# A graph layer with a mixture of experts: possibly empty expert tiles moved into the middle of a chunk, eight token slots, Gram matmuls beside the transposes

## The chip, the core and the metric

The kernel runs on one core of one Trainium2 chip. The core's engines run side by side, each through its own list of instructions in order: TensorE (PE in the profile; PEld is its weight load), VectorE (DVE), ScalarE (ACT), GpSimd (POOL) and SyncE (SP). They meet through semaphores. The metric is the device time of one execution in microseconds (us), lower is better. About 0.5% is what a measurement of this kernel can tell from no change.

## The reference

3125 nodes of 256 numbers go through a layer norm, then a graph convolution over 53125 edges plus a linear attention, then a second layer norm and a mixture of 8 experts, of which each node uses 2:

```python
xn = _layernorm(x)
# graph: msgs = edge_weight * xn[src]; agg = segment_sum(msgs, dst)
#        gnn  = relu(((1 + eps) * xn + agg) @ w1 + b1) @ w2 + b2
# mix:   q, k, v = heads(xn @ Wq.T + bq), ...; p = k^T v / 3125; mix = (q p) @ Wfc.T + bfc
x = x + gnn + mix
# ffn:   xn2 = layernorm(x) * gamma + beta; logits = xn2 @ Wr + br
#        top 2 experts, softmax over the two;  y = sum_e w_e * (gelu(xn2 @ W1[e] + b1[e]) @ W2[e] + b2[e])
x = x + ffn
```

`dst` is sorted. Everything is float32.

## The kernel before

**Node tiles and chunks.** A node tile is 125 nodes, and there are 25. `BLOCKS = (7, 8, 4, 3, 3)` cuts them into five blocks. A block is loaded and normalised as one, and later it is one chunk of the expert stage.

**Start.** SP loads the blocks; DVE and ACT normalise them (`xn`); SP stores the rows to HBM (`xn_rows`), where POOL gathers them from. PE transposes `xn` in pairs of node tiles (L1283), and ACT copies each pair out of PSUM twice, as `xnT` and as the start of `aggT`. Between certain pairs PE has a step of the edge preparation (`edges(0)` to `edges(3)`, L1259 to L1269), and DVE's counterpart waits for it inside DVE's list: DVE's `edges(3)` (from L960) waits for PE's L1266, and only behind it does DVE normalise the last block (`normalise(4)`). POOL's first gather waits until all five blocks are stored.

**Rounds.** The edges make 104 groups of 512, and two groups make a round: 52 rounds. For round n POOL issues 8 indirect gathers of 128 rows (L703) into a ring slot, DVE makes 8 weighted one-hots (L997), PE multiplies (L1363), ACT copies the result, PE transposes it (`settle`, L1370), and DVE adds it into `aggT` (L1016). POOL gathers two rounds ahead (`LEAD`). The ring has 2 slots, and from round `RA = 14` it has 5, because three lie in `xnT`, which is free once all 25 `mixrow` steps are done.

**Gram and mix.** PE forms `xn^T xn` (L1291, `gram`) and the column sums of `xn` (L1292, a matmul against ones) for each block, then ten small `mix` steps that fold the attention into one 256 x 256 matrix, then 25 `mixrow` products.

**Expert chunks.** When the rounds that touch a chunk's nodes are settled (`READY`), PE and DVE run `z` (L1403), `route` (y tiles L1411, transposes L1429, logits L1438, ranks L1446), and `table` (L1482), which sorts the chunk's 2 x 125 x n (node, expert) pairs into expert tiles of 128. A chunk of n node tiles has `MT` such tiles, of which `MIN_TILES` are surely used, and the others only if the counts need them. The tiles of a chunk are numbered with the surely used ones first.

**One expert tile k.** POOL gathers 128 token rows into `ue` (L734, `GA = 3` tiles ahead, `S4 = 4` slots, so that the gather of k+3 waits until PE has transposed tile k-1); SP loads the expert's first weights, 512 KB, into `w1s` (4 slots); PE does the first layer of k (L1508, 16 matmul instructions), the transposes of k+1 (L1495) and the second layer of k-1 (L1521); DVE evacuates the transposes (L1202) and the output (L1212, `ye`, two buffers); ACT does the gelu (L888) and stores `ye` to `y_rows`. For a tile that may be empty PE reads a flag: where it is unset, its matmuls are left out, and only the semaphores are raised; the gather, the evacuations, the gelu and the store still run.

**End.** `fetch` gathers for each node its two rows of `y_rows` (L760), `back` adds them on DVE (L1234), and SP stores the rows.

**Order.** Three lists that are the same for all engines set it: `PREFIX` (rounds with Gram and mix steps), `EARLY` (rounds mixed with `mixrow`, routing and tiles) and `TAIL`. If a flag computed from `dst` says that a chunk would be touched too late, `LATE` replaces `EARLY`. At the first table the list before reads Route 0,2, Round 19, Table 0, Round 20, then the first gathers of chunk 0 (`row`). At the end of a chunk the loads (`weights`) and gathers (`row`) of the next chunk's first three tiles stand between its last tiles, then `head`, the next chunk's first transposes.

## Time and profile before

| | us |
|---|---|
| median of 3 runs | 870.01 (869.19 to 874.13) |
| the profiled execution | 873.8 |
| its span, first to last instruction | 872.0 |
| PE busy | 616.0 (71%) |
| POOL busy | 529.7 (61%) |
| DVE / ACT busy | 365.0 / 190.6 |
| mean granted TensorE clock | 0.846 of full |

All rows further down come from that one execution; its times count from the span's start. A timeline row gives the start, the time from the first start to the last end of the merged instructions, the engine, the line, the tiles as out<-in, the count, and in brackets how long the engine had been idle before and what ended that. "issue" means that nothing the profile shows was waited for. A busy share is a mean over stages with different limits, so it is read stage by stage.

### The profile page before, as it was taken

What the parts mean: (1) busy time and instruction counts of PE and PEld (TensorE: products, weight loads), DVE (VectorE), ACT (ScalarE), POOL (GpSimd) and SP (SyncE); (2) the same over time, 40 slices, a digit from 0 to 9 for tenths busy, and PEclk for the clock granted to TensorE, in tenths of its full rate; (3) what the DMA queues carried; (4) which work ended last, traced back from release to release, by engine and by line L of the source; (5) the groups of instructions that cost most, each with busy time, mean ns of one, the idle gap of its engine ahead of it and who ended that gap; (6) DMA issues with size and microseconds to landing.
All of it is one profiled execution on the core that took longest, in us unless ns stands there. A gap on an engine that the chain in (4) does not pass through costs nothing.

```text
span 872.0 us, 13387 instructions
## 1 busy us (share of the span) xinstructions
PE 616.0 (71%) x3491; PEld 464.4 (53%) x3492; DVE 365.0 (42%) x1358; ACT 190.6 (22%) x514; POOL 529.7 (61%) x576
## 2 busy tenths in 40 slices
PE   1599675863765677676976789996679945784970
PEld 1345342751353355455664569875568734674860
DVE  5611225532156343232347334455434542442672
ACT  1920110000110121111131212332223322422230
POOL 1163777776777777777776357677637617762402
PEclk9999896985775697788978789999879976987995
DMA  7551338333343674555374467846565625755762
GB/s 208 166 176 54 97 108 296 105 107 96 103 147 100 199 212 137 166 165 172 104 238 106 139 209 242 252 143 197 156 200 165 182 86 171 248 154 170 217 187 85
DMA packets 71268, 140.97 MB, mean 162 GB/s; under 512 B 13924, under 2 KB 33568, under 8 KB 70673
## 3 DMA queue, kind: packets, MB, share of 16 engines
q0 software_dynamic: 26448, 72.26, 28.9%
q1 hardware_dynamic: 32344, 56.48, 21.0%
q10 hardware_dynamic: 12384, 11.15, 3.8%
q8 instruction: 41, 0.67, 0.3%
q14 instruction: 51, 0.42, 0.2%
HBM read 119.09 MB, written 20.74 MB: 160 GB/s over the span
## 4 chain that ended last, share of the span: by engine, by line
PE 40%; POOL 27%; issue 12%; DVE 8%; DMA 5%; ACT 4%; PEldq 1%; ACTq 1%; SPq 1%; DVEq 1%; POOLq 0%; PEld 0%
POOL ring L703 16%; PE bank L1508 12%; PE bank L1521 11%; POOL xnT L703 10%; PE bank L1363 5%; PE bank L1291 3%; PE bank L1403 2%; DMA shared<-in_W 2%; PE bank L1495 2%; PE bank L1292 2%; PE bank L1411 1%; POOL ue L734 1%; DMA y_rows<-ye 1%; DVE onehot L997 1%; ACT xnT L778 1%
## 5 line engine op out<-in xcount | busy, mean ns | idle before, releaser
L703 POOL DMA_INDIRECT ring<-xn_rows,srct x240 | 227.9, 949 | 124.9 <-issue 73.9
L703 POOL DMA_INDIRECT xnT<-xn_rows,srct x176 | 169.8, 965 | 53.7 <-issue 53.7
L997 DVE TENSOR_SCALAR onehot<-iotaP,rel,wt 128x64 f32<-128x64 f32 x416 | 99.1, 334 | 221.0 <-PE bank L1363 221.0
L1508 PE MATMUL bank<-xfTe,shared 128*128 128x128 f32 x1104 | 150.0, 294 | 15.3 <-DVE xfTe L1202 10.9
L1508 PEld LDWEIGHTS bank<-xfTe,shared 128*128 128x128 f32 x1104 | 145.1, 209 | 19.6 <-DVE xfTe L1202 13.0
L734 POOL DMA_INDIRECT ue<-u_rows,tok_all x85 | 80.9, 952 | 105.9 <-PE bank L1495 77.5
L1521 PE MATMUL bank<-w2e,hT 128*128 x552 | 135.9, 391 | 9.8 <-ACT hT L888 5.3
L888 ACT ACTIVATE hT<-bank,b1T 128x128 f32<-128x128 f32 x340 | 97.4, 368 | 192.0 <-PE bank L1508 163.4
L1363 PE MATMUL bank<-ring,onehot 128*64 128x256 f32 x480 | 78.7, 485 | 58.6 <-DMA ring<-xn_rows,srct 54.9
L1521 PEld LDWEIGHTS bank<-w2e,hT 128*128 128x128 f32 x552 | 102.5, 196 | 24.3 <-issue 12.2
L1202 DVE TENSOR_SCALAR xfTe<-bank,gammaT,betaT 128x128 f32<-128x128 f32 x170 | 61.7, 404 | 65.9 <-PE bank L1495 64.0
L821 ACT ACTIVATE agg_rows<-bank 128x256 f32<-128x256 f32 x52 | 20.0, 385 | 315.3 <-PE bank L1363 315.3
L1363 PEld LDWEIGHTS bank<-ring,onehot 128*64 128x64 f32 x480 | 40.1, 171 | 88.7 <-DMA ring<-xn_rows,srct 59.7
L1212 DVE TENSOR_TENSOR ye<-bank,b2e 128x256 f32<-128x256 f32 x85 | 36.0, 424 | 108.9 <-PE bank L1521 74.7
L1363 PE MATMUL bank<-xnT,onehot 128*64 128x256 f32 x352 | 59.2, 495 | 15.9 <-DMA xnT<-xn_rows,srct 15.7
L1495 PE MATMUL bank<-ident,ue 128*128 128x128 f32 x148 | 30.9, 294 | 38.7 <-DMA ue<-u_rows,tok_all 19.0
L1363 PEld LDWEIGHTS bank<-xnT,onehot 128*64 128x64 f32 x352 | 29.8, 173 | 39.8 <-DMA xnT<-xn_rows,srct 17.3
L760 POOL DMA_INDIRECT ring<-y_rows,backi x26 | 24.7, 948 | 30.9 <-DMA y_rows<-ye 20.3
L1495 PEld LDWEIGHTS bank<-ident,ue 128*128 128x128 f32 x148 | 19.8, 152 | 41.1 <-issue 41.1
L1016 DVE TENSOR_TENSOR aggT<-aggT,bank 128x128 f32 x104 | 29.5, 284 | 19.5 <-issue 12.1
L1283 PE MATMUL bank<-ident,shared 125*128 125x125 f32 x50 | 13.4, 428 | 31.3 <-ACT shared L790 19.0
L760 POOL DMA_INDIRECT xnT<-y_rows,backi x24 | 22.8, 950 | 16.6 <-issue 16.6
(182 smaller groups left out, 575.4 us busy)
## 6 DMA issues: line engine op xcount, KB each, us to landing
shared<-in_W SPq DMA_DIRECT2D x69, 512.0 KB
y_rows<-ye ACTq DMA_DIRECT2D x85, 128.0 KB
w2e<-in_W SPq DMA_DIRECT2D x1, 4096.0 KB, 16.9
ring<-xn_rows,srct POOLq DMA_INDIRECT x240
xnT<-xn_rows,srct POOLq DMA_INDIRECT x176
out<-xres SPq DMA_DIRECT2D x25, 112.0 KB
ue<-u_rows,tok_all POOLq DMA_INDIRECT x85
b2e<-in_b SPq DMA_DIRECT2D x1, 1024.0 KB
```

What stands on the lines that cost most here:

```text
L703: pool.indirect_dma_start(out=msg_at(r * RT + j), out_offset=None, in_=xn_rows, in_offset=bass.IndirectOffsetOnAxis(ap=at(j), axis=0)).the ...
L734: pool.indirect_dma_start(out=ue[:, k % S4, :], out_offset=None, in_=u_rows[chunk_of(k)], in_offset=bass.IndirectOffsetOnAxis(ap=at, axis= ...
L760: pool.indirect_dma_start(out=msg_at(2 * s + a), out_offset=None, in_=y_rows[c], in_offset=bass.IndirectOffsetOnAxis(ap=backi[:, a, t:t + ...
L888: ins = act.activation(hT[:, k % 2, m, :], bank[1 + k % 2][:, m * P:(m + 1) * P], ACT.Gelu, bias=b1T[:, bass.ds(e * HC + m, 1)])
L997: ins = dve.tensor_scalar(onehot[:, k % 2 * RT + j, :], iotaP[0:LANES, 0:W], rel_flat[:, bass.ds(t + j, 1)], wt[:, bass.ds(t + j, 1)], ALU ...
L1016: dve.tensor_tensor(window, window, turned[:, :, h, :], ALU.add).then_inc(group_added, 1)
L1202: ins = dve.tensor_scalar(xfTe[:, k % 2, c, :], bank[0][:, c * P:(c + 1) * P], gammaT[:, c:c + 1], betaT[:, c:c + 1], ALU.mult, ALU.add)
L1212: dve.tensor_tensor(ye[:, k % 2, :], bank[3][:, 0:D], b2e[:, bass.ds(e, 1), :].rearrange("p a d -> p (a d)"), ALU.add).then_inc(ye_ready, 1)
L1363: ins = pe.matmul(bank[6 + b][h * W:(h + 1) * W, 0:D], onehot[:, b * RT + h * G + j, :], msg_at(r * RT + h * G + j), start=(j == 0), stop= ...
L1495: ins = pe.transpose(bank[0][:, c * P:(c + 1) * P], ue[:, k % S4, c * P:(c + 1) * P], ident[:])
L1508: ins = pe.matmul(bank[1 + k % 2][:, m * P:(m + 1) * P], w1s[:, k % S4, c, m * P:(m + 1) * P], xfTe[:, k % 2, c, :], start=(c == 0), stop= ...
L1521: ins = pe.matmul(bank[3][:, 0:D], hT[:, k % 2, m, :], w2e[:, bass.ds(e, 1), m, :].rearrange("p a d -> p (a d)"), start=(m == 0), stop=(m ...
```

## The change

- `BLOCKS` becomes (7, 7, 4, 4, 3): the chunks have 21, 21, 15, 15 and 13 expert tiles (before 21, 23, 15, 13, 13), of which 14, 14, 8, 8 and 6 are sure (before 14, 16, 8, 6, 6). `READY` becomes 32, 60, 76, 94 groups (before 32, 64, 82, 94).
- `IDS` orders a chunk's tiles as sure ones, then the possibly empty ones, then the last `LAST_TILES = 6` sure ones. `iotaM`, from which the tables are made, and the row of `y_rows` that a tile is stored to follow this order.
- `ue` has `UE = 8` slots and POOL gathers `GA = 4` tiles ahead, so that the gather of k+4 waits for the transposes of tile k-4. The first four gathers of a chunk stand right behind its `table`; the weights stay three tiles ahead.
- `EARLY` leaves 6 tiles of a chunk to its end (`KEEP` was 10) and has fewer tiles between the routing steps. In `TAIL` the routing of chunk 4 begins at once, and the tiles of chunk 3 stand between its steps.
- Gram of the first three blocks (18 node tiles) is issued right behind each transposed pair, in front of the edge steps that follow; `PREFIX` keeps blocks 3 and 4. It has 7 rounds (before 8), and `RA` is 12.
- The column sums come from one DVE reduction over `xnT`, and `mix` 4 transposes the other way round.
- The one-hot of lanes in `table` compares two bf16 tiles (`iotaB`, `lanef`). `trin` moves into `xnT`. The loop form of tiles (`tiles`) in `LATE` is unrolled.

```diff
-BLOCKS = (7, 8, 4, 3, 3)
+BLOCKS = (7, 7, 4, 4, 3)
-RA = 14
+RA = 12
+UE = 8
+LAST_TILES = 6
+MIN_TILES = [-(-2 * n * TP // P) for n in COUNTED]
+IDS = [list(range(low - LAST_TILES)) + list(range(low, m)) + list(range(low - LAST_TILES, low)) for low, m in zip(MIN_TILES, MT)]
...
-        ue = sb("ue", [P, S4, D])
+        ue = sb("ue", [P, UE, D])
...
-        GA, WA = 3, 3
+        GA, WA = 4, 3
+        EARLY_GRAM = 3
...
-        for b in range(NB):
-            PREFIX += [("group", b), ("gram", b)]
-        for n in range(1, MIX_STEPS + 1):
-            PREFIX += [("group", NB + n - 1), ("mix", n)]
+        for b in range(EARLY_GRAM, NB):
+            PREFIX += [("round", b - EARLY_GRAM), ("gram", b)]
+        R0 = NB - EARLY_GRAM
+        for n in range(1, MIX_STEPS + 1, 2):
+            PREFIX += [("round", R0), ("mix", n), ("mix", n + 1)]
+            R0 += 1
...
             z, y, unit, logits, ranks, table = routing(c)
             some(left)
             out.append(z)
             some(fill)
             out.extend((y, unit))
-            some(left, fill, left)
+            some(left, fill)
             out.append(logits)
-            some(left, fill)
+            some(fill)
             out.append(ranks)
             some(left, fill)
-            out.append(table)
+            out += [table] + first_rows(c)
             some(fill)
-            return out + ahead(c, left)
+            return out
...
+        TAIL = [z, y, unit] + with_weights(NCH - 2, over) + [("head", NCH - 2)] + tiles[:2] + [logits] + tiles[2:4] + [ranks] + tiles[4:sure + 1]
+        TAIL += [table] + first_rows(NCH - 1) + with_weights(NCH - 1, tiles[sure + 1:]) + [("head", NCH - 1)]
...
+            def gather_tokens(k):
+                wait_from(pool, ueT_psum, k - UE + 1)
+                pool.indirect_dma_start(out=ue[:, k % UE, :], out_offset=None, in_=u_rows[chunk_of(k)],
+                                        in_offset=bass.IndirectOffsetOnAxis(ap=tok_all[:, k:k + 1], axis=0)).then_inc(ue_in[k % UE], 16)
...
+            def gram_of(b):
+                if b == NB - 1:
+                    dve.wait_ge(xnT_ready, len(PAIRS))
+                    dve.tensor_reduce(s_col, xnT[:], AX_X, ALU.add).then_inc(s_ready, 1)
...
-                    dve.tensor_tensor(lane_hot_all[:, 0:2 * n, :], iotaP[0:TP, :].unsqueeze(1).broadcast_to([TP, 2 * n, P]),
+                    dve.tensor_tensor(lane_hot_all[:, 0:2 * n, :], iotaB[0:TP, :].unsqueeze(1).broadcast_to([TP, 2 * n, P]),
                                       lanef_all[:, 0:2 * n].unsqueeze(2).broadcast_to([TP, 2 * n, P]), ALU.is_equal)
...
+            def gram_tiles(t0, t1):
+                for t in range(t0, t1):
+                    for m in range(KC):
+                        ins = pe.matmul(bank[2 + m][:, 0:D], xn[:, t, m * P:(m + 1) * P], xn[:, t, :], start=(t == 0), stop=(t == NT - 1))
+                return ins
+
             for n, (t0, nt) in enumerate(PAIRS):
                 if n in (2, 4, 7, 9):
                     edges((2, 4, 7, 9).index(n))
...
                 ins.then_inc(xnT_psum, 1)
+                if t0 < TILE0[EARLY_GRAM]:
+                    gram_tiles(t0, t0 + nt)
...
                 with pe.If(this == 0):
-                    steps(q, k, used=False)
...
+                    first_layer(k, used=False)
+                    u_transposes(k + 1, used=is_sure(k + 1))
+                    if not first:
+                        if is_sure(k - 1):
+                            second_layer(k - 1)
+                        else:
+                            second_if_used(k - 1)
```

Counted in the lists that the code builds: before, Round 20 stands between Table 0 and the chunk's first gather, and 39 rounds and the tokens of tiles 0 to 20 are gathered ahead of chunk 1's first token; after, 36 rounds and the same tokens.

## Rows read from the trace of the kernel before

**Rows 1.** Windows: stretch: us, PE PEld DVE ACT POOL busy, PEclk, DMA share, GB/s
```profile
40.40:277.00 236.60, 170.73 (x778) 105.57 (x777) 82.49 (x325) 27.69 (x58) 167.04 (x176) 0.82 0.43 130
277.00:481.00 204.00, 142.76 (x829) 106.79 (x831) 85.71 (x338) 35.17 (x97) 150.79 (x157) 0.81 0.55 163
481.00:847.00 366.00, 290.74 (x1837) 242.94 (x1837) 166.01 (x587) 104.63 (x318) 202.45 (x212) 0.89 0.62 185
...
540.00:560.00 20.00, 20.00 (x142) 17.87 (x142) 7.63 (x24) 6.10 (x21) 12.52 (x14) 1.00 0.84 257
```
**Rows 2.** Timeline of POOL: first gather, round 16, chunk 0, chunk 1, the last fetch
```profile
40.36 1.11 POOL L703 DMA_INDIRECT ring<-xn_rows,srct  x1 [35.82 <-DMA xn_rows<-shared]
...
217.15 0.95 POOL L703 DMA_INDIRECT xnT<-xn_rows,srct  x1 [0.30 <-issue]
...
289.18 0.95 POOL L734 DMA_INDIRECT ue<-u_rows,tok_all  x1 [0.30 <-issue]
...
487.88 0.95 POOL L734 DMA_INDIRECT ue<-u_rows,tok_all  x1 [12.23 <-PE bank L1495]
...
855.33 0.95 POOL L760 DMA_INDIRECT ring<-y_rows,backi  x1 [20.35 <-DMA y_rows<-ye]
```
**Rows 3.** Waits: engine, tile, line <- who ended it: total us, times, longest
```profile
POOL ue L734 <- PE bank L1495: 77.5, 21, 15.9
...
POOL ring L703 <- PE bank L1363: 15.1, 3, 11.2
```
**Rows 4.** Timeline of PE: tables 0 and 1, z of chunk 1, chunk boundary, last matmul
```profile
284.37 0.67 PE L1482 MATMUL bank<-tile_val,turn_region 125*128 125x42 bf16 x14 [8.77 <-DVE tile_val L1178]
...
412.90 3.65 PE L1403 MATMUL bank<-aggT,gw 128*128 128x500 f32 x8
...
480.18 0.79 PE L1482 MATMUL bank<-tile_val,turn_region 125*128 125x46 bf16 x16 [9.10 <-DVE tile_val L1178]
...
490.66 1.89 PE L1521 MATMUL bank<-w2e,hT 128*128 x8
...
504.33 0.66 PE L1495 MATMUL bank<-ident,ue 128*128 128x128 f32 x2 [6.77 <-DMA shared<-in_W]
...
844.88 1.99 PE L1521 MATMUL bank<-w2e,hT 128*128 x8 [1.99 <-ACT hT L888]
```
**Rows 5.** Timeline of PE at the start: an edge step, transposes, Gram tiles, a column-sum matmul
```profile
34.07 0.60 PE L1266 MATMUL bank<-w2e,ones 104*128 104x104 f32 x2
...
46.05 1.51 PE L1283 MATMUL bank<-ident,shared 125*128 125x125 f32 x6 [0.73 <-ACT aggT L779]
47.35 1.92 PE L1291 MATMUL bank<-shared 125*128 125x256 f32 x4
...
51.78 0.59 PE L1292 MATMUL bank<-shared,ones 125*1 125x256 f32 x2
52.30 1.13 PE L1291 MATMUL bank<-shared 125*128 125x256 f32 x4
```
**Rows 6.** Timeline of DVE: its step behind PE's L1266
```profile
34.71 0.25 DVE L960 CAST basei<-bank 1x104 int32<-1x104 f32 x1 [3.50 <-PE bank L1266]
```
**Rows 7.** Lines by form, DVE: the lane one-hot of seven node tiles, busy and mean ns
```profile
L1170 DVE TENSOR_TENSOR turn_region<-iotaP,lanef 125x1792 bf16<-125x1792 f32 x1 | 2.0, 2026 | 0.0
```
**Rows 8.** The page's costliest groups: the first layer of all used tiles
```profile
L1508 PE MATMUL bank<-xfTe,shared 128*128 128x128 f32 x1104 | 150.0, 294 | 15.3 <-DVE xfTe L1202 10.9
```
**Rows 9.** Timeline of PE: first layers of three tiles, a round before the third
```profile
525.49 1.95 PE L1508 MATMUL bank<-xfTe,shared 128*128 128x128 f32 x16
...
529.22 1.95 PE L1508 MATMUL bank<-xfTe,shared 128*128 128x128 f32 x16
...
535.20 1.95 PE L1508 MATMUL bank<-xfTe,shared 128*128 128x128 f32 x16
```
**Rows 10.** Timeline of DVE: an output evacuation behind an empty tile's store
```profile
503.55 0.42 DVE L1212 TENSOR_TENSOR ye<-bank,b2e 128x256 f32<-128x256 f32 x1 [3.83 <-DMA y_rows<-ye]
```

More of the change, by code:

```diff
@@ L469, in build @@
         turns = (NR - LEAD - R1) // (2 * DEEP)
-        LATE = [("mixrow", t) for t in range(G0 - NB - MIX_STEPS, NT)]
+        LATE = [("mixrow", t) for t in range(NT)]
         for n in range(R0, R1):
@@ L477, in build @@
         for c in range(NCH - 1):
-            LATE += routing(c) + ahead(c, [])
+            LATE += routing(c) + first_rows(c)
             if c < NCH - 2:
-                LATE += tiles(c)
-        done = MT[NCH - 2] - len(left)
-        LATE += [("tile", n) for n in range(T0[NCH - 2], T0[NCH - 2] + done)]
-        fetches = [("fetch", t) for t in range(min(FR, FIRST[NCH - 2]))]
-        fetched, added = len(fetches), 0
-        TAIL = phase(NCH - 1, [], left) + [("tile", n) for n in range(T0[NCH - 1], T0[NCH])]
@@ L487, in build @@
[L487 to L499 removed]
+                LATE += with_weights(c, []) + [("head", c)] + [("tile", n, True) for n in range(T0[c], T0[c + 1] - (len(over) if c == NCH - 3 else 0))]
@@ new lines, in build @@
+        z, y, unit, logits, ranks, table = routing(NCH - 1)
+        tiles = [("tile", n) for n in range(T0[NCH - 2], T0[NCH - 1])]
+        sure = len(tiles) - LAST_TILES
+        TAIL = [z, y, unit] + with_weights(NCH - 2, over) + [("head", NCH - 2)] + tiles[:2] + [logits] + tiles[2:4] + [ranks] + tiles[4:sure + 1]
+        TAIL += [table] + first_rows(NCH - 1) + with_weights(NCH - 1, tiles[sure + 1:]) + [("head", NCH - 1)]
+        at, fetched = 0, 0
+        for item in list(TAIL):
+            at += 1
+            for _ in range({"z": 2, "route": 2, "tile": 1}.get(item[0], 0)):
+                if fetched < FIRST[NCH - 2] and (item[0] != "tile" or item[1] >= T0[NCH - 2]):
@@ L500, in build @@
                     TAIL.insert(at, ("fetch", fetched))
                     at, fetched = at + 1, fetched + 1
+        added = 0
+        for n in range(T0[NCH - 1], T0[NCH]):
+            TAIL.append(("tile", n))
+            for _ in range(2):
+                if fetched < FIRST[NCH - 1] and fetched < added + FR:
+                    TAIL.append(("fetch", fetched))
+                    fetched += 1
+                if added < fetched - 2:
+                    TAIL.append(("back", added))
+                    added += 1
@@ L512, in run @@
             for kind, *a in items:
-                if kind == "tiles":
-                    _, i0, turns = a
-                    with eng.Fori(0, turns) as q:
-                        for k in range(S4):
-                            do["tile"](q, i0 + k)
-                elif kind == "rounds":
+                if kind == "rounds":
                     r0, turns = a
```

296 lines of the change are left out of this document (123 added, 173 removed).

## Prediction

> **What bounds the kernel now.** The table of windows comes first [rows 1]. From 40 to 481 us POOL is busy 167.0 of 236.6 and 150.8 of 204.0 us. The reader should not take that for idle time: each gather runs 0.95 us and the next starts 0.30 us behind it [rows 2], so a gather costs 1.25 us, and 176 + 157 of them take 417 of those 441 us. POOL has no pause there, while PE is busy 71%. From 481 to 847 us it is the other way round: POOL's 212 instructions fill 265 of 366 us, and PE is busy 291. Behind 847 nothing runs on PE. The waits then say how the two hold each other up [rows 3]: POOL waited 77.5 us in 21 places for PE's token transposes (the token slots), and 15.1 us in 3 places, all at the start, for PE's round matmuls (the two ring slots). The timeline of PE shows what the second regime loses [rows 4]: 9.10 us for DVE's table at 480.18, and a hole at a chunk's end up to 504.33. So the sum has three parts: POOL's queue up to table 1, PE's list from there to its last matmul, and the tail.
>
> **Gram beside the transposes, column sums on DVE.** Removed are 25 column-sum steps on PE of 0.52 us each (51.78 to 52.30, [rows 5]), and 18 of 25 Gram tiles leave the stretch in which the first rounds wait for PE. Of the 7 that stay (1.1 us each) four stand behind round 0 and three behind round 1, and a round's 8 gathers take 10.0 us, so POOL's three waits go: 15.1 us, less the 0.30 that each gather has anyway, is 14.2 us gained. What hides the mix steps is that same 10.0 us per round; the reduction on DVE has 6250 elements per partition, by proportion to 1792 in 2.03 us [rows 7] about 7 us, once, and nothing needs it until mix 4 two rounds later, so I take 0 for it; without that cover it costs up to 7.
>
> The moved Gram tiles stand in front of the edge steps, though, and there it costs. PE's L1266 starts at 34.07 [rows 5]; DVE had waited 3.50 us for it [rows 6], and only behind it normalises the last block, for whose stored rows POOL's first gather at 40.36 waits [rows 2]. In front of L1266 there will be 13 Gram tiles, 26 transposes and two smaller steps, from PE's start at about 18.5. At the low level a Gram tile takes 1.9 us and six transposes take 1.5; at 52 us, after PE had run without a gap from 46, a Gram tile takes 1.1 [rows 5]. If PE rises likewise: two tiles at 1.75, eleven at 1.06, transposes 4.4, edge steps 1.6, together 21.2, so L1266 at 39.7, 5.6 us late. If it never rises: 13 x 1.75 + 7.2 + 2.5 gives 51, 17 late. If it all fell into today's gaps, 0. I take 5.6, because the new list has no gap in which PE could fall back; 0 and 17 stay for the range. The Trainium skill ("TensorE: Matmul & The Clock Gate", Part 1) says that the throttled state is the default and that activity lifts it; rows 5 agree, Gram's first tile taking 1.92 us and the third 1.13, and by that rule the sum is the one with 5.6.
>
> So POOL starts at 46.0 instead of 40.36.
>
> **Tokens right behind the table.** 22 rounds (220.6 us) and the odd 2 us bring POOL to table 0 at 268.6. Before, the table's matmul ended at 285.0, 68 us after round 15's last gather (217.15, [rows 2, 4]); the chain between is all DVE, ACT and slow PE steps, and nothing in it waits for a later gather. After, round 15 is gathered at 208.4, so the table comes at 277. Before, one more round stood in between, and POOL came at 289.18 and did not wait [rows 2]; after, POOL stands 8 us with only tokens left to issue. Net at this point: token 0 goes out at 277 with one round fewer done, so only 2 us are won of the 14.2.
>
> **Up to table 1.** Blocks of 7 and READY 60 let chunk 1's routing begin two rounds earlier, and 36 rounds are gathered ahead of it, not 39. From token 0 of chunk 0 that is 14 rounds and 21 tokens, 133 gathers or 167 us: POOL is there at 444. PE: round 29 is gathered 78 gathers after 277, at 375; that round and three tiles, two of them empty, take about 12 us; from z of chunk 1 to its table were 68 us (412.90 to 481, [rows 4]), less two tiles of 3.73 (525.49 to 529.22, [rows 9]) and one node tile of about 2.5 (an estimate from z's 3.65 us for four): table at 445. Both agree, so there is no wait, and POOL's 12.23 us there [rows 2] are gone. PE passes table 1 at 444 instead of 480, 36 us earlier.
>
> **From table 1 to the last matmul.** Before: 480.2 to 846.9 [rows 4], 366.7 us. PE had then 16 rounds, 53 used tiles and 10 node tiles ahead; after, it has 18, 54 and 11. (69 of 85 tiles are used, 1104 instructions at 16 each [rows 8]; counted from the reference's routing they are 18, 20, 11, 10, 10 per chunk before and 18, 18, 11, 12, 10 after.) A round among tiles adds 5.98 - 3.73 = 2.25 [rows 9]: +4.5 + 3.7 + 2.5 = 10.7.
> The empty tiles: from the end of the last first layer to the next chunk's head took 13.7 us, 490.66 to 504.33 [rows 4], of which two second layers are 3.5, so three empty tiles and the drain cost 10.2; four such ends lie in this stretch, 41 us. They are slow because each still stores its output, there are two `ye` buffers, and the evacuation waits for the store before last (3.83, [rows 10]). In the middle the chain is the same, but a second layer and the next transposes lie beside it, and the drain falls to a gelu. The bounds are 0 and 10.2 per chunk; I take 5 for the three (one store less the work beside it) and 2.5 for the drain. That is 4 x 7.5, and 5 more for chunk 4, whose empty tiles used to come after the last matmul: 35, a gain of 6.
> Eight slots: POOL's 77.5 us of waits become lead, worth to PE only where PE now waits for a token or starts slowly after a hole. Between 0 and 20; I take 10. All 242 gathers left need 303 us, less than PE's list. The other waits for tables stay: the same tile and round stand in front of them.
> Sum: 366.7 + 10.7 - 6 - 10 = 361, so the last matmul ends at 805.
>
> **The bf16 lane compare.** 1792 elements take 2.03 us [rows 7]. If halved, 1 us on each of five tables; if not, 0. I take 0, since the second operand repeats one element 128 times and no row of before shows such an operand run faster in 2-byte form; the 5 stay in the range. The Trainium skill ("Vector Engine (DVE) Microarchitecture Reference", 5.1) reports that an operation with such an operand of 2-byte elements ran in its slowest mode; no row before shows it, and by it the sum is this one too.
>
> **Tail.** From 846.9 to 872.0, 25.1 us; the first of the last fetches goes out at 855.33 [rows 2], behind the stores of three empty tiles. After, a used tile comes last: its evacuation and one store, about 5, in place of 8.4. So 21.7, and the span ends at 827. The profiled execution lay 1.8 above its span and 3.8 above the median: 827 + 1.8 - 3.8 = **825**. LN, mixrow (seven per round in place of five, about 7 us in a round of 10), and the unrolled `LATE` are taken at 0.
>
> **Rivals.**
> - PE stays at the low level among the transposes: POOL starts 11 us later still and is the bound up to table 1: 836. For it, the transposes of before run slowly throughout; against it, their gaps are gone. 0.12.
> - Empty tiles cost in the middle what they cost at the end (10.2 in place of 5, five chunks, +26) and POOL, with no round left to issue behind `table`, stands as at table 0 at two more of them without PE having lead (+7): 858. For it, the store wait of rows 10 is untouched. 0.16.
> - Slower than before: the transfers. With five tiles per round, PE's cycle of 21 us needs 5 x 768 KB and a round's 1 MB, 4.9 MB or 233 GB/s, over some 300 us; today that holds for 60. 540 to 560 shows 257 GB/s at a share of 0.84 [rows 1]. If weights, gathers and stores together sustain less than 233, weights come late and every tile waits; at 200 the cycle is 24.5, 50 us more: 875. It decides the sign below about 203 GB/s. 0.08.
> - Better: the empty tiles hide wholly (-25): 800. 0.10.
> - It does not do what it says: a chunk read too early would send all engines through `LATE`. Counted from `dst`, group 60 starts at node 1810, past 1749, and the others likewise, so no: 0.
>
> **How the numbers follow.** The forecast, 825, has 0.54; its own range is 812 to 845. The five cases leave out 875 and the far end of 800, so the range is 800 to 860. 0.5% is what a measurement can tell here. Faster by more holds in the forecast, the first, the fourth and most of the second: 0.87; within, 0.05; slower 0.08.
>
> **What would show it.** First gather at 46 and no wait for round matmuls up to 100; POOL standing about 8 us at the first token and not at chunk 1's; PE's table 1 at 444; no hole of 10 us at a chunk's end, and about 5 around each group of empty tiles; POOL's wait for L1495 well below 77.5; 22 us from the last matmul to the end. Wrong if table 1 comes after 455, if weights end PE's waits, or if the holes only move.

## The result: 0.8% faster, where 5% was forecast

The changed kernel takes 866.7 us against 874.7 (medians of 20 runs each): a ratio of 0.992, 95% interval 0.9897 to 0.9944. The forecast was 825 us in a range of 800 to 860, so the sign was right and the size was not. The profiled execution spans 860.9 us, against 872.0 before and 827 in the forecast's sum. In the changed kernel the gathers are at L689, the token gathers at L711, the tables' list matmuls at L1460, token transposes at L1472, first and second layers at L1484 and L1496, the edge step that was L1266 at L1240.

Where along the span did it part from the forecast? The start of each table's first list matmul on PE, the end of the last matmul and the span (us) tell it; two kernels of the experiments below stand beside them. Each row is one execution, and the changed kernel's lay 4 us under its median (862.6 and 866.7), so differences of a few us between rows are not settled.

| | table 0 | table 1 | table 2 | table 3 | table 4 | last matmul | span |
|---|---|---|---|---|---|---|---|
| before | 284.4 | 480.2 | 612.1 | 703.8 | 766.5 | 846.9 | 872.0 |
| forecast | 277 | 445 | | | | 805 | 827 |
| changed | 273.4 | 446.3 | 567.0 | 677.8 | 763.3 | 842.0 | 860.9 |
| changed, tokens behind a round | 272.6 | 440.1 | 561.7 | 660.5 | 747.8 | 827.1 | 845.9 |
| before, sums on VectorE only | 269.7 | 465.3 | 599.9 | 688.8 | 751.2 | 831.4 | 856.5 |

Up to table 1 the forecast holds to 2 us, in part by luck: POOL began 2.0 us late, table 0 came 3.6 us early, and POOL then stood 6.7 us at table 1, which the forecast did not have. From the last matmul to the end it was 19 us, not 22. All 34 us that are missing lie between table 1 and the last matmul: 395.7 us instead of 361. The windows by stage, of the changed kernel (columns as in [rows 1], which they answer):

```profile
446.00:842.00 396.00, 310.51 (x1923) 254.72 (x1923) 173.12 (x618) 105.25 (x320) 223.78 (x236) 0.90 0.59 180
...
446.00:567.00 121.00, 103.15 (x681) 84.68 (x681) 57.04 (x215) 33.04 (x102) 80.44 (x85) 0.94 0.65 199
567.00:678.00 111.00, 83.84 (x517) 63.77 (x517) 50.13 (x199) 26.57 (x79) 74.78 (x79) 0.87 0.57 169
678.00:764.00 86.00, 60.01 (x338) 48.97 (x335) 28.30 (x110) 23.83 (x66) 47.30 (x50) 0.86 0.56 170
764.00:842.00 78.00, 63.51 (x398) 57.30 (x396) 37.66 (x97) 21.81 (x73) 21.25 (x22) 0.93 0.59 178
```

Behind table 1 PE idles 85.5 us (396.0 less 310.5); before it idled 75.3 (366.0 less 290.7, [rows 1]), and the forecast had it at some 60 (361 less 290.7 and the 10.7 of added work). So 26 of the missing 34 us are idle time of PE and 9 are busy time. Of the four stages below the dots the second and third, table 2 to table 4, have the lowest busy share and granted clock. Now POOL's timeline, the changed kernel: its first gather, the first token gather of each chunk and the first of the last fetches; it answers [rows 2].

```profile
48.00 1.10 POOL L689 DMA_INDIRECT ring<-xn_rows,srct  x1 [42.60 <-DMA xn_rows<-shared]
...
274.85 0.94 POOL L711 DMA_INDIRECT ue<-u_rows,tok_all  x1 [6.80 <-DVE tok_all L1165]
...
447.68 0.94 POOL L711 DMA_INDIRECT ue<-u_rows,tok_all  x1 [6.70 <-DVE tok_all L1165]
...
568.22 0.94 POOL L711 DMA_INDIRECT ue<-u_rows,tok_all  x1 [14.46 <-DVE tok_all L1165]
...
679.04 0.94 POOL L711 DMA_INDIRECT ue<-u_rows,tok_all  x1 [12.28 <-DVE tok_all L1165]
...
764.52 0.94 POOL L711 DMA_INDIRECT ue<-u_rows,tok_all  x1 [21.86 <-DVE tok_all L1165]
...
844.61 0.94 POOL L737 DMA_INDIRECT ring<-y_rows,backi  x1 [33.17 <-DMA y_rows<-ye]
```

POOL stands at all five tables. The waits view of the changed kernel has it in one line, which takes the place of the 77.5 us of [rows 3]; behind it, PE's tables, which answer [rows 4]:

```profile
POOL ue L711 <- DVE tok_all L1165: 62.1, 5, 21.9
```

```profile
273.45 0.67 PE L1460 MATMUL bank<-tile_val,turn_region 125*128 125x42 bf16 x14 [8.37 <-DVE tile_val L1155]
...
446.28 0.67 PE L1460 MATMUL bank<-tile_val,turn_region 125*128 125x42 bf16 x14 [8.62 <-DVE tile_val L1155]
...
839.98 1.99 PE L1496 MATMUL bank<-w2e,hT 128*128 x8 [1.54 <-DVE ye L1187]
```

What POOL's wait does is seen one stage later. From 568.22 to 666.8 POOL issues 79 gathers without a gap (98.6 us at 1.25), then waits 12.28 for the next table: gathers and wait are the whole stage of 110.8 us. PE meanwhile, in the changed kernel's timeline at chunk 2's four empty tiles:

```profile
612.05 1.99 PE L1496 MATMUL bank<-w2e,hT 128*128 x8 [1.54 <-ACT hT L860]
613.97 1.95 PE L1341 MATMUL bank<-xnT,onehot 128*64 128x256 f32 x16
615.85 0.44 PE L1348 MATMUL bank<-ident,agg_rows 128*128 128x128 f32 x2
626.95 0.66 PE L1472 MATMUL bank<-ident,ue 128*128 128x128 f32 x2 [10.67 <-issue]
...
634.06 0.41 PE L1472 MATMUL bank<-ident,ue 128*128 128x128 f32 x2 [2.15 <-DMA ue<-u_rows,tok_all]
635.43 6.66 PE L1381 MATMUL bank<-aggT,gw 128*128 128x500 f32 x8 [0.96 <-issue]
```

The tokens for which it waits were issued late, by POOL in the changed kernel at:

```profile
618.25 0.95 POOL L711 DMA_INDIRECT ue<-u_rows,tok_all  x1 [0.30 <-issue]
619.50 0.95 POOL L711 DMA_INDIRECT ue<-u_rows,tok_all  x1 [0.30 <-issue]
```

They belong to the last empty tile and to the used tile behind it. PE's row says only "issue", but a token gather of this kernel takes 3.9 us from issue to landing (the median), so the first landed at about 622.2, an estimate. VectorE's evacuation for that empty tile waited for PE's sequencer and started at 624.17:

```profile
624.17 0.73 DVE L1178 TENSOR_SCALAR xfTe<-bank,gammaT,betaT 128x128 f32<-128x128 f32 x2 [4.33 <-PEq L1469]
```

An empty tile waits for its token gather like any other, so a late POOL is paid in the group of empties. Run e2 below tests this reading.

### The profile page after: what moved, and what is told of

The parts are those of the page before. It is cut to its first block, busy times and chain, and to the rows that moved or that the text cites. A ratio compares the mean times of both kernels' runs of the same rounds, so it can differ in the third digit from the quotient of the medians.

```text
span 860.9 us, 13156 instructions
## 1 busy us (share of the span) xinstructions
PE 600.7 (70%) x3441; PEld 463.2 (54%) x3441; DVE 371.4 (43%) x1360; ACT 191.2 (22%) x512; POOL 526.6 (61%) x585
## 3 DMA queue, kind: packets, MB, share of 16 engines
q0 software_dynamic: 26448, 72.26, 29.5%
## 4 chain that ended last, share of the span: by engine, by line
PE 34%; POOL 31%; issue 14%; DVE 9%; DMA 5%; ACT 3%; PEld 1%; DVEq 1%; PEldq 1%; SPq 1%; ACTq 0%; POOLq 0%
POOL ring L689 19%; PE bank L1484 11%; POOL xnT L689 10%; PE bank L1496 9%; PE bank L1341 4%; PE bank L1381 2%; POOL ue L711 2%; PE bank L1389 2%; PE bank L1472 1%; PE bank L1249 1%; DMA ue<-u_rows,tok_all 1%; DVE onehot L969 1%; DMA y_rows<-ye 1%; PE bank L1416 1%; DMA xres<-in_x 1%
## 5 line engine op out<-in xcount | busy, mean ns | idle before, releaser
L689 POOL DMA_INDIRECT ring<-xn_rows,srct x224 | 212.2, 947 | 110.5 <-issue 67.9
L689 POOL DMA_INDIRECT xnT<-xn_rows,srct x192 | 181.8, 947 | 58.5 <-issue 58.2
L1484 PE MATMUL bank<-xfTe,shared 128*128 128x128 f32 x1104 | 146.7, 290 | 13.4 <-DVE xfTe L1178 10.1
L1484 PEld LDWEIGHTS bank<-xfTe,shared 128*128 128x128 f32 x1104 | 141.9, 205 | 18.3 <-DVE xfTe L1178 16.1
L1496 PE MATMUL bank<-w2e,hT 128*128 x552 | 137.0, 393 | 17.4 <-DVE ye L1187 8.3
L711 POOL DMA_INDIRECT ue<-u_rows,tok_all x85 | 80.6, 948 | 87.5 <-DVE tok_all L1165 62.1
L1496 PEld LDWEIGHTS bank<-w2e,hT 128*128 128x128 f32 x552 | 102.6, 196 | 33.8 <-issue 22.0
L1341 PE MATMUL bank<-ring,onehot 128*64 128x256 f32 x448 | 73.6, 486 | 48.7 <-DMA ring<-xn_rows,srct 48.7
L1178 DVE TENSOR_SCALAR xfTe<-bank,gammaT,betaT 128x128 f32<-128x128 f32 x170 | 61.7, 404 | 89.5 <-PE bank L1472 84.8
L1341 PEld LDWEIGHTS bank<-ring,onehot 128*64 128x64 f32 x448 | 37.1, 172 | 78.0 <-DMA ring<-xn_rows,srct 52.8
L1341 PE MATMUL bank<-xnT,onehot 128*64 128x256 f32 x384 | 61.9, 478 | 21.3 <-DMA xnT<-xn_rows,srct 18.4
L1472 PE MATMUL bank<-ident,ue 128*128 128x128 f32 x148 | 30.8, 292 | 40.6 <-DMA ue<-u_rows,tok_all 20.0
L1341 PEld LDWEIGHTS bank<-xnT,onehot 128*64 128x64 f32 x384 | 31.7, 169 | 44.5 <-DMA xnT<-xn_rows,srct 20.0
L1472 PEld LDWEIGHTS bank<-ident,ue 128*128 128x128 f32 x148 | 19.7, 151 | 43.6 <-issue 39.4
L988 DVE TENSOR_TENSOR aggT<-aggT,bank 128x128 f32 x104 | 29.6, 284 | 20.5 <-issue 8.1
L1381 PE MATMUL bank<-aggT,gw 128*128 128x500 f32 (+1 forms) x56 | 29.0, 673 | 10.8 <-DVE aggT L988 7.0
```

Source lines behind the costliest of these rows:

```text
L689: pool.indirect_dma_start(out=msg_at(r * RT + j), out_offset=None, in_=xn_rows, in_offset=bass.IndirectOffsetOnAxis(ap=at(j), axis=0)).the ...
L711: pool.indirect_dma_start(out=ue[:, k % UE, :], out_offset=None, in_=u_rows[chunk_of(k)], in_offset=bass.IndirectOffsetOnAxis(ap=tok_all[: ...
L1178: ins = dve.tensor_scalar(xfTe[:, k % 2, c, :], bank[0][:, c * P:(c + 1) * P], gammaT[:, c:c + 1], betaT[:, c:c + 1], ALU.mult, ALU.add)
L1341: ins = pe.matmul(bank[6 + b][h * W:(h + 1) * W, 0:D], onehot[:, b * RT + h * G + j, :], msg_at(r * RT + h * G + j), start=(j == 0), stop= ...
L1381: ins = pe.matmul(bank[4 + m][:, 0:nt * TP], gw1[:, k, m * P:(m + 1) * P], aggT[:, k, cols], start=(k == 0), stop=(k == KC - 1))
L1472: ins = pe.transpose(bank[0][:, c * P:(c + 1) * P], ue[:, k % UE, c * P:(c + 1) * P], ident[:])
```

## Theories and experiments

**Theory C**: the first four token gathers stand right behind the table, at the head of POOL's queue; the 62 us that POOL stands there are lost to the rounds and tokens behind them, and PE pays between tables 2 and 3. **Rival A**: PE's own list sets the pace, and empty tiles cost in the middle what they cost at the end. Each run below is timed beside the kernel before; ratios are against it, with 95% intervals.

**e1: the empties in front of the last tile.**

```diff
-IDS = [list(range(low - LAST_TILES)) + list(range(low, m)) + list(range(low - LAST_TILES, low)) for low, m in zip(MIN_TILES, MT)]
+LAST_SURE = 1
+IDS = [list(range(low - LAST_SURE)) + list(range(low, m)) + list(range(low - LAST_SURE, low)) for low, m in zip(MIN_TILES, MT)]
...
```

> The changed kernel with the possibly empty tiles of each chunk right in front of its last tile, in place of six tiles ahead of it. Theory A (an empty tile costs in the middle what it costs at the end, since its store, its gelu and its two evacuations stand in the same chain, and the holes only move): 864 to 871 us, no difference that can be told from the changed kernel's 867. The prediction's step (the move is worth 6 us in the chunks behind table 1 and 5 more in the last): 872 to 880. Rival B (in the middle the empties are worse, since VectorE makes one-hots for the rounds between them and their tokens come late): 855 to 862.

Measured: 883.0 us, 1.0114 (1.0072 to 1.0156), 16 us slower than the changed kernel. Theory A falls: the place six tiles ahead is worth 16 us against the one in front of the last tile, more than the 6 us behind table 1 and the 3 in the tail that the prediction gave the move. The kernel before had the empties behind the last tile, one place further; that place was not run in the changed kernel. By the tables' times the loss comes some 5 us at a time, in four of five stages: table 1 at 452.0 (446.3), table 2 at 577.2, table 3 at 688.2, table 4 at 779.1, span 882.7.

**e2: the first tokens behind the round that follows the table.**

```diff
-            out += [table] + first_rows(c)
+            out.append(table)
             some(fill)
-            return out
+            return out + first_rows(c)
```

> The changed kernel with the first four token gathers of a chunk behind the round that follows its table, as the kernel before had one round between them, in place of right behind the table. Theory C (POOL's 62 us of waits for the table are lost issue time, and tokens and rounds between tables 2 and 3 come late for it; the 10.7 us hole at 627 is such a one): POOL's wait for the table falls below 30 us, the hole at chunk 2's empty tiles is 4 to 6 us shorter, 855 to 862 us. Rival A (from table 1 on PE's own list with its holes sets the pace, POOL's waits are only its slack): the waits fall all the same, 864 to 870 us.

Measured: 850.3 us, 0.9743 (0.9703 to 0.9782). One line moved, and 16 us are gained, twice what the whole change brought. Only POOL's list has these gathers, so no other engine's order changes. POOL's timeline of this kernel at tables 2 and 3, and PE's at the same four empty tiles:

```profile
562.94 0.94 POOL L711 DMA_INDIRECT ue<-u_rows,tok_all  x1 [5.01 <-DVE tok_all L1165]
...
661.78 0.94 POOL L711 DMA_INDIRECT ue<-u_rows,tok_all  x1 [10.36 <-DVE tok_all L1165]
```

```profile
617.23 0.66 PE L1472 MATMUL bank<-ident,ue 128*128 128x128 f32 x2 [6.16 <-DVE ye L1187]
```

At table 2 POOL stands 5.0 us instead of 14.5, and not at all at tables 0 and 1; the hole shrinks from 10.67 to 6.16 and ends on an evacuation, no longer on a token. The table of times above shows the two places of the gain: 6.2 us up to table 1, and 12 between table 2 and table 3 (98.8 us in place of 110.8). Theory C holds, though not to its numbers: POOL's wait for tables fell from 62.1 to 37.2 us, not below 30 (table 4 keeps 21.8 of them), and the time is 5 us under its range.

**e3: empty tiles not stored** (their rows, which nothing reads, are filled once from a constant).

```diff
+                def store():
+                    act.wait_ge(prefilled, (chunk_of(k) + 1) * 32)
+                    act.dma_start(y_rows[chunk_of(k)][at:at + P, :], ye[:, k % 2, :]).then_inc(y_stored[k % 2], 16)
...
+                    if_used(act, k, store, lambda: act.sem_inc(y_stored[k % 2], 16))
```

> The changed kernel, but an empty tile's output is not stored: its rows, which no token reads, are filled once from a constant tile during the rounds (two transfers per chunk, some 4.5 MB in all). Gelu, both evacuations and the waits stay. Theory A1 (of an empty tile's price the two-buffer store wait is most): the four groups of empty tiles behind table 1 shrink from some 5.7, 15.8, 5 and 8 us to under half, 848 to 856 us. Rival A2 (the price is the chain gelu, evacuation, semaphore and branch on PE, and the store lies beside it): 862 to 868 us.

Measured: 872.6 us, 0.9992 (0.9962 to 1.0021), slower by 0.7%. In its timeline the group of four still has its hole:

```profile
631.65 0.66 PE L1487 MATMUL bank<-ident,ue 128*128 128x128 f32 x2 [9.75 <-issue]
```

So the store, which the prediction put first in an empty tile's price, is not what PE waits for there. That does not clear the store where tokens come in time: this kernel's tokens are late, and in e2's the hole ends on an output evacuation at 616.01, which itself had waited 0.87 us for a store. Why e3 became slower (4.5 MB more to write, or a branch more on ScalarE) was not separated.

**e4: four slots, three tokens ahead, the rows behind the leftover tiles as before.**

```diff
-UE = 8
+UE = 4
...
-        GA, WA = 4, 3
+        GA, WA = 3, 3
...
-            return [("row", c, j) for j in range(GA)]
+            return []
...
-                    out.append(("weights", c, j))
+                    out += [("weights", c, j), ("row", c, j)]
```

> The changed kernel with four token slots, three tokens ahead, and a chunk's first tokens beside its first weights behind the leftover tiles, as before. Theory A (PE waited for tokens hardly at all, so eight slots buy POOL's lead and nothing else): POOL waits some 75 us for the token transposes again, no wait for the table to speak of, 862 to 870 us. The prediction's step (slots are worth 10 us to PE): 873 to 880. Rival C (the early tokens behind the table cost more than the slots bring): 855 to 862.

Measured: 870.3 us, 0.9974 (0.9949 to 0.9998), 0.3 us above theory A's range; POOL waits 61.7 us for the token transposes again. Against the changed kernel it is 4 us slower, against e2 20. So slots and lead are worth little while the first tokens stand right behind the table, and more once a round stands between. The next four runs therefore start from e2's kernel, 850 us.

**f1: Gram around the rounds again** (`EARLY_GRAM` 0 and the old order of the first rounds), the sums still on VectorE.

```diff
-        for b in range(EARLY_GRAM, NB):
-            PREFIX += [("round", b - EARLY_GRAM), ("gram", b)]
-        R0 = NB - EARLY_GRAM
+        PREFIX += [("gram", 0), ("round", 0), ("gram", 1), ("gram", 2), ("round", 1), ("gram", 3), ("gram", 4)]
+        R0 = 2
```

> The kernel with the first tokens behind the round that follows the table (850 us), and Gram out of the transposes again: all 25 tiles around the first three rounds, as before; the column sums stay on VectorE. By the prediction's step (14.2 us of POOL waits against a start 5.6 us later, and POOL the bound up to table 1) it is 7 to 10 us slower: POOL starts near 41, waits some 15 us for round matmuls, 857 to 861 us. Rival G (the crowded start, 6.4 us later than before, and the DVE steps behind it cost what the waits bring): 846 to 853. Rival G2 (the Gram move is where the forecast went, and undoing it gains): 836 to 843.

Measured: 845.3 us, 0.9666 (0.9632 to 0.9699), 5 us faster. None of the three expectations had it quite, but the sign is against the prediction's step: POOL starts early again, and still doesn't wait for round matmuls (0.3 us up to 110). POOL's timeline of f1:

```profile
40.39 1.10 POOL L688 DMA_INDIRECT ring<-xn_rows,srct  x1 [34.98 <-DMA xn_rows<-shared]
```

The two profiled executions end together (845.6 and 845.9): f1 is 6.4 us ahead at table 1, 4.5 at table 3, and level at table 4. The 5 us rest on the medians.

**f2: node blocks as before**, with seven slots, which is what fits beside them.

```diff
-BLOCKS = (7, 7, 4, 4, 3)
+BLOCKS = (7, 8, 4, 3, 3)
...
-UE = 8
+UE = 7
```

> The same 850 us kernel with node blocks 7 8 4 3 3 again (seven token slots, since eight do not fit beside the larger blocks). The prediction took the blocks for a shift of work across table 1, worth little themselves: 847 to 856 us. Rival D (with 7 7 4 4 3, 18 rounds instead of 16 and one used tile more lie behind table 1, in the part where PE is the bound, and two of the chunks' groups of empty tiles change): undoing it gains, 835 to 845. Rival E (table 1 comes 36 us later and chunk 2's routing lacks rounds to hide it): 858 to 868.

Measured: 866.7 us, 0.992 (0.9896 to 0.9943). Rival E: the blocks are worth 16 us in this kernel, the eighth slot's share among them, which was not separated. Table 1 comes 25.6 us later, and only 8 of them come back behind it.

**f3: the empties in front of the last tile**, e1's edit.

> The same 850 us kernel with the possibly empty tiles right in front of each chunk's last tile. In the changed kernel this cost 16 us. If that is the price of the place itself (a drained pipe at each of five chunk ends): 863 to 870 us again. If it came from POOL's late tokens, which the round behind the table has mended: 851 to 857.

Measured: 868.2 us, 0.9939 (0.9913 to 0.9965), 18 us slower. The price belongs to the place.

**f4: five slots, three tokens ahead.**

```diff
-UE = 8
+UE = 5
...
-        GA, WA = 4, 3
+        GA, WA = 3, 3
```

> The same 850 us kernel with five token slots and three tokens ahead in place of eight and four. The prediction's step (the slots are worth 10 us to PE): 858 to 863 us. If they are worth what lies between this kernel and the one with four slots and the rows behind the leftover tiles: 868 to 873. If PE waited for tokens hardly at all and the place of the rows did it: 848 to 853.

Measured: 873.9 us, 0.9989 (0.9971 to 1.0008), 24 us slower. With the rows at this place the slots and the fourth tile of lead are worth twice the 10 us forecast. It is not their price alone: e4, with a slot less but the rows behind the leftover tiles, took no longer (870.3), so the price hangs on where the rows stand.

Undone one by one, blocks, empties and slots cost 16, 18 and 24 us, 58 together, in a kernel that is 23 us faster than before. Either the prices overlap, or something else in the change costs. Both, as the next runs show.

**g1: e4's and e1's edits together.**

> The changed kernel with two parts undone together: four token slots (rows behind the leftover tiles) and the empty tiles in front of each chunk's last one. Undone alone, from the 850 us kernel, slots and row place cost 20 us and the empties 18. Theory S (the prices add up, each is its own stretch of PE's list): 884 to 890 us. Rival O (the parts overlap: whichever of them is missing, the same holes are left): 868 to 876.

Measured: 876.3 us, 1.0033 (1.0007 to 1.006). They overlap: with the slots gone the empties' place is worth 6 us, with the empties gone slots and rows are worth 8, both together 26.

**g2: g1 with the old blocks**, so that of the change Gram, the sums, the compare, the shorter lists and the new code for empty tiles are left, the empties standing in front of a chunk's last tile and not behind it; **g4: g2 with f1's Gram edit**, so that Gram goes back too.

> As the run before, and node blocks 7 8 4 3 3 again too: of the change only Gram in the transposes, the column sums on VectorE, the bf16 compare and the shorter lists (twelve ring rounds, six leftover tiles) stay. By the prediction's steps (8.6 us gained at POOL's start, little of it kept): 866 to 872 us. Theory G (Gram in the transposes costs 5 to 7): 877 to 884. If blocks add to slots and empties as they did alone (16 us): over 895.

> As the kernel with only Gram and the sums left, but Gram around the first rounds as before: of the change to the start only the column sums on VectorE stay. Theory G (the sums alone take POOL's three waits for round matmuls away, 14 us; where Gram stands adds only delay): POOL starts near 40.4, no wait for round matmuls, 5 us faster than the run with Gram in the transposes. The prediction's step (the waits go because 18 Gram tiles leave that stretch): some 8 to 15 us of those waits come back and the time is equal or slower.

Measured: g2 894.1 us, 1.0238 (1.0194 to 1.0282); g4 888.0, 1.0158 (1.011 to 1.0205). Both guesses for g2 that kept below 884 fell; the blocks do add, 18 us over g1. g4 is 6 us faster than g2, as theory G had it, with its first gather at 40.99. But g4 is slower than before by 14 us, though it keeps the sums on VectorE, which alone gain 14 (h3 below). Against h3, which has the sums and nothing else of the change, g4 is 29 us slower (888.0 and 859.0). So what is left in g4 besides the sums, the lists above all, costs 29 us, and the prediction had the lists at nothing.

**g3: f1's kernel with leftover tiles around the last z; h1: that edit alone on the changed kernel.**

```diff
-        TAIL = [z, y, unit] + with_weights(NCH - 2, over) + [("head", NCH - 2)] + ...
+        ww = with_weights(NCH - 2, over)
+        TAIL = ww[:2] + [z] + ww[2:4] + [y, unit] + ww[4:] + [("head", NCH - 2)] + ...
```

> The 845 us kernel (rows behind the round, Gram as before) with chunk 2's last leftover tiles ahead of the last chunk's z and between z and its node tiles, where PE stands 3.8 and 2.5 us and then runs z and the node tiles in 5.3 and 5.4 us at a low granted clock. Theory P (PE's list is the bound there): both holes filled and the clock kept, 833 to 840 us. Rival U (the chain from the last round over z to table 4 is the bound, and the tiles delay it): 844 to 850.

> The changed kernel (867 us) with only its last list mended: two of chunk 2's leftover tiles ahead of the last chunk's z and between z and its node tiles. Theory P (the new order of the last list, which the prediction did not cost at all, takes two holes and a low clock, some 8 us of the stage from table 3 to table 4): 857 to 862 us. Rival U (there the end is set by POOL, which is late from table 3 on because its rows stand behind the tables): 864 to 868.

Measured: g3 838.5 us, 0.9613 (0.9576 to 0.965), the fastest of all: 36 us below the kernel before, 28 below the changed one. h1 861.1 us, 0.9856 (0.9814 to 0.9897); the interval touches the changed kernel's, and the profiled span, 861.2, is no shorter, so of h1 alone the 6 us are likely, not settled. The mechanism is plain in the timelines of PE behind table 3, the changed kernel's first and then g3's:

```profile
681.71 1.15 PE L1348 MATMUL bank<-ident,agg_rows 128*128 128x128 f32 x4
686.52 4.18 PE L1381 MATMUL bank<-aggT,gw 128*128 128x375 f32 x8 [3.66 <-DVE aggT L988]
693.19 4.34 PE L1389 MATMUL bank<-gw,aggT 128*125 128x256 f32 x12 [2.49 <-ACT aggT L815]
```

```profile
661.53 3.75 PE L1484 MATMUL bank<-xfTe,shared 128*128 128x128 f32 x16 [3.33 <-issue]
...
667.95 2.69 PE L1381 MATMUL bank<-aggT,gw 128*128 128x375 f32 x8
...
674.20 2.80 PE L1389 MATMUL bank<-gw,aggT 128*125 128x256 f32 x12
```

Without tiles, z and the node tiles stand behind holes of 3.66 and 2.49 us and run in 4.18 and 4.34; with them they run in 2.69 and 2.80, and one hole is left. The first step behind the hole pays instead (3.75 for a first layer that otherwise takes 1.95), but once, not twice.

**h2: the kernel before with six leftover tiles.**

```diff
-        KEEP = 10
+        KEEP = 6
```

> The kernel before with six tiles of a chunk kept for the next chunk's routing in place of ten, as the changed kernel keeps them, and nothing else. Theory L (the holes of z, routing and table lose fill work, so part of what the other parts bring only pays for this): 879 to 886 us. Rival N (fill work is not what the routing lacks): 872 to 876.

Measured: 877.1 us, 1.0046 (1.0019 to 1.0073): 0.5%, less than theory L had, so the fewer leftover tiles are some 4 of those 29 us, as far as one alone can tell.

**h3: the kernel before with only the column sums on VectorE.**

```diff
-                    ins = pe.matmul(bank[4][0:1, 0:D], ones[0:TP, 0:1], xn[:, t, :], start=(t == 0), stop=(t == NT - 1))
...
+            def gram_of(b):
+                if b == NB - 1:
+                    dve.wait_ge(xnT_ready, len(PAIRS))
+                    dve.tensor_reduce(s_col, xnT[:], AX_X, ALU.add).then_inc(s_ready, 1)
```

> The kernel before with only the column sums moved from TensorE to VectorE: 25 steps of 0.52 us leave the first rounds, one reduction of 6.7 us comes, Gram stays around the rounds. Theory G (the sums alone are what made POOL wait 15.1 us for round matmuls): those waits go, table 0 some 12 to 15 us earlier than 284, 860 to 868 us. The prediction's step (Gram's 18 tiles are most of it): 8 us or more of the waits stay, 868 to 873. Rival H (POOL's lead is lost to the token slots behind table 0): waits go, 870 to 874.

Measured: 859.0 us, 0.9847 (0.9804 to 0.989). This one part, alone, brings 14 us, nearly twice what the whole change brings. POOL's waits of h3 from 40 to 110 us, all of them:

```profile
POOL ring L704 <- DMA xn_rows<-shared: 35.8, 1, 35.8
POOL ring L704 <- issue: 16.7, 55, 0.3
```

The 15.1 us of [rows 3] are gone, without any move of Gram. Table 0 comes 14.7 us earlier than before, the last matmul 15.5, the end 15.5: the shift of POOL's queue goes through to the end, with 12.2 us at table 2 the least of it. PE's part in this was larger than the prediction had it: Gram and sums kept PE busy 44.7 us before (29.5 for L1291, 15.2 for L1292), and Gram alone takes 23.5 in h3. That is 21 us less, where 25 times 0.52 makes 13: the same 100 Gram matmuls, too, took 6 us less without the sums between them.

## Why the prediction was right where it was, and wrong in its sum

**What bounds the kernel.** Right for POOL's queue up to table 1: h3 moved it by 14.7 us and the end by 15.5. For the stretch behind table 1 it took an average for a bound (below).

**"Gram beside the transposes, column sums on DVE".** The 14.2 us are real, and the reduction is as cheap as said: 6.66 us at its one place, against 7 by proportion. The attribution was wrong. "18 of 25 Gram tiles leave the stretch in which the first rounds wait" is not what removed the waits; the 25 column-sum steps were enough (h3, f1). What Gram's move adds is only its delay, 5 us in f1 against e2 and 6 in g4 against g2: the first gather came at 48.00, not 46.0 (the runs with the same start lie between 46.8 and 48.2). PE in the changed kernel, around the edge step (it answers [rows 5]), and VectorE's step behind it ([rows 6]):

```profile
29.91 0.27 PE L1237 MATMUL bank<-ident,w2e 128*104 128x128 f32 x1
33.72 0.83 PE L1263 MATMUL bank<-ident,shared 125*128 125x125 f32 x4 [3.54 <-ACT aggT L756]
34.35 3.43 PE L1249 MATMUL bank<-shared 125*128 125x256 f32 x8
...
38.04 1.90 PE L1249 MATMUL bank<-shared 125*128 125x256 f32 x8
...
41.93 0.37 PE L1240 MATMUL bank<-w2e,ones 104*128 104x104 f32 x2
```

```profile
42.34 0.26 DVE L932 CAST basei<-bank 1x104 int32<-1x104 f32 x1 [7.89 <-PE bank L1240]
```

The prediction said that the new list has no gap in which PE could fall back. It has: PE waited 3.54 us for ScalarE's evacuation of the transposes, and the next two Gram tiles took 3.43 us in place of 1.90. The granted clock was 1.00 from 24 to 29 us, ahead of the hole. The window from 35 to 40 us of the changed kernel has a mean of 0.75, so PE was at 1.2 GHz for part of it and at 2.4 for the rest:

```profile
35.00:40.00 5.00, 5.00 (x22) 4.13 (x22) 0.00 (x0) 4.14 (x6) 0.00 (x0) 0.75 0.34 106
```

With that hole L1240 came at 41.93 instead of 39.7, and the first gather 2.0 us later than forecast. The first rival, PE low throughout, did not come true either: from 38 to 42 us the granted clock was 1.00 again. The "low level" that the prediction read off [rows 5] was a reading of durations: the trace of the kernel before has a granted clock of 1.00 there. That of h3, whose start is the same, has 0.50 from 40 to 49 us and 1.00 from 51 to 54, which bears the reading out. The Trainium skill ("TensorE: Matmul & The Clock Gate", Part 1) has the throttled level as the default that activity releases; these rows agree with it, a hole bringing the low level back, and the prediction used the rule for the rise alone.

**"Tokens right behind the table".** At table 0 right: the table at 273.4 (277), POOL standing 6.8 us (8). At table 1 PE was right to 2 us (446.3), but "no wait" was not: POOL stood 6.7.

**"From table 1 to the last matmul" is the step that failed**: 361 us in the sum, 395.7 measured. It failed at three places.
- "All 242 gathers left need 303 us, less than PE's list. The other waits for tables stay: the same tile and round stand in front of them." PE's waits did stay (tables at 8.6, 7.3, 6.9 and 6.2 us). But POOL's own queue was not looked at table by table. Between tables 2 and 3 it had no slack: 79 gathers and the wait make up the stage. A queue that has 58 us to spare over 361 had none in this one, and what it lost at table 2 came back to PE as late tokens. e2 prices it: 16 us, of which 9 lie behind table 1 (387.0 in place of 395.7).
- The gains of 6 and 10 us for empties and slots were not too large. Undone one at a time in e2's kernel they cost 18 (f3) and 24 us (f4), undone together 26 (g1). They didn't show as gains, because the rows behind the table nearly cancel the slots (e4 870, changed 867, e2 850), and because what the change does besides its named parts costs 29 us (g4 against h3).
- The last list was taken at nothing. With z ahead of the leftover tiles the stage from table 3 to table 4 took 85.5 us; before it took 62.8 with four used tiles less, which at the pitch of 3.73 ([rows 9]) makes 77.7. That is 8 us too many, and g3 is faster than f1 by 7.

Even in g3, with the first and the third mended, this stretch takes 382.5 us in the profiled execution. So some 21 of the 34 missing us are left, and their cause stays open.

The runs also form a chain from the kernel before to the changed one, each link the difference of two medians:

| link | us |
|---|---|
| sums on VectorE (before to h3) | -14 |
| lists, compare, code and place of the empty tiles (h3 to g4) | +29 |
| Gram beside the transposes (g4 to g2) | +6 |
| blocks (g2 to g1) | -18 |
| empties six tiles ahead of the end (g1 to e4) | -6 |
| slots, lead and rows behind the round (e4 to e2) | -20 |
| rows right behind the table (e2 to changed) | +16 |

The gains of blocks, empties and slots overlap, so in another order they would share their 44 us otherwise. Of the 51 us on the plus side the prediction had only Gram's delay and one wait of POOL, at table 0; they are why 58 us of gains left some 7.

The counts themselves were right: 18 rounds and 54 used tiles behind table 1 stand in the trace, and the page's group of first layers in the changed kernel has the 69 tiles of [rows 8]:

```profile
L1484 PE MATMUL bank<-xfTe,shared 128*128 128x128 f32 x1104 | 146.7, 290 | 13.4 <-DVE xfTe L1178 10.1
```

**The bf16 compare.** Right. Lines by form, the changed kernel:

```profile
L1147 DVE TENSOR_TENSOR turn_region<-iotaB,lanef 125x1792 bf16<-125x1792 bf16 x2 | 4.0, 2024 | 0.1
```

2.02 us in 2-byte form, 2.03 before ([rows 7]). The Trainium skill ("Vector Engine (DVE) Microarchitecture Reference", 5.1) reports that a two-source operation with 2-byte operands, one of which read one element 16 times, ran in the slowest mode; with 128 times the trace agrees.

**The rivals.** Transfers did not decide: the stages ran at 169 to 199 GB/s, and weights ended PE's wait once behind table 1, for 3.0 us. The second rival had the mechanism that came true, POOL standing at tables "with no round left to issue", but at 7 us and a chance of 0.16, and bound to a price for the empties under which their place is worth nothing, which e1 refutes. Of the prediction's own signs of being wrong, "if the holes only move" is the one that came, with the 10.67 us at chunk 2's empty tiles.

**What stays open.** Why blocks, slots and empties overlap as they do was not taken apart; that each keeps POOL's lead over PE alive is only argued. Of the 29 us between h3 and g4, h2 shows some 4 and the last list (g3 against f1) some 7, if they add; the rest was not tried one by one.

## What to carry to other kernels

Slack of an in-order queue is to be counted stage by stage, from one wait to the next, and not over the whole stretch: a wait put at the head of such a queue delays whatever stands behind it, even if its own engine "has time" over the stretch. Put work that doesn't depend on the wait ahead of it; here one moved line gave 16 us. Cost every list that a change rewrites, not only the steps that it names, and try the smallest part alone: here it was worth nearly twice the whole.

## What the runs showed of the hardware beyond expectation

In this kernel a hole on PE is paid twice, as idle time and in the matmuls behind it. In the changed kernel z's eight matmuls of 500 columns took 6.66 us at 635.43, behind the holes of 10.67 and 2.15; for the chunk before they took 3.79, where the hole of 3.26 us had a first layer between itself and z, and that first layer took 3.16 us in place of 1.95. From 635.4 to 642.1 the granted clock was 0.54, nearly all of it at 1.2 GHz; from 528.4 to 532.2 it was 0.92. The changed kernel's timeline, and the windows from just before the slow one:

```profile
528.45 3.79 PE L1381 MATMUL bank<-aggT,gw 128*128 128x500 f32 x8
```

```profile
620.00:640.00 20.00, 9.44 (x28) 6.11 (x29) 4.04 (x11) 2.86 (x11) 15.12 (x17) 0.61 0.59 181
```

So a part of the idle time came back as busy time. The added work behind table 1, forecast at 10.7 us from durations at full clock, measured nearly 20 (310.5 less 290.7). About half of the excess is z and the node tiles, 7.3 us more (27.8 and 20.5) for one node tile at a forecast of 2.5; the mean clock of the whole stretch is no lower than before (0.90 and 0.89).
